# Latent attention with experts: rotary queries of two heads in one score operand

**Trace summary.** The page is one execution under the profiler, slowest core; times in us unless marked ns, Lnnn a source line. Parts: engine busy times, 40 slices in busy tenths (PEclk is TensorE's granted clock), DMA queues, the critical chain, the costliest instruction groups (busy, mean ns, idle before and its releaser), DMA issues. The chain is left out here.

```text
span 1997.2 us, 32077 instructions
## 1 busy us (share of the span) xinstructions
PE 1849.3 (93%) x9892; PEld 1598.4 (80%) x9893; DVE 1069.0 (54%) x2524; ACT 632.1 (32%) x1475; POOL 864.0 (43%) x854
## 2 busy tenths in 40 slices
PE   5879998999899998999959999999799999999990
PEld 4368887888788887888847888888699999999990
DVE  2657786877767786877546744444422222222224
ACT  0234443544434443544321111111233233233320
POOL 1223333633344334633330156522745555566755
PEclk9989999999999999999969999999899999999996
DMA  9531120433023120423063144311544444446987
GB/s 294 191 116 33 59 105 17 125 98 140 17 88 104 67 105 17 125 76 140 1 231 134 47 152 143 134 63 19 184 166 152 140 168 168 137 155 195 216 181 181
DMA packets 113435, 243.70 MB, mean 122 GB/s; under 512 B 23081, under 2 KB 41385, under 8 KB 110142
## 3 DMA queue, kind: packets, MB, share of 16 engines
q1 hardware_dynamic: 85768, 158.35, 23.8%
q0 software_dynamic: 18880, 74.72, 12.9%
q10 hardware_dynamic: 8698, 9.51, 1.6%
HBM read 177.24 MB, written 86.93 MB: 132 GB/s over the span
## 5 line engine op out<-in xcount | busy, mean ns | idle before, releaser
L65 PE MATMUL ps_routed<-wt_hi,h_tile_hi 128*128 x632 | 211.6, 335 | 5.1 <-DVE h_tile_lo L2208 5.1
L67 PE MATMUL ps_routed<-wt_hi,h_tile_lo 128*128 x632 | 205.0, 324 | 0.0
L66 PE MATMUL ps_routed<-wt_lo,h_tile_hi 128*128 x632 | 204.3, 323 | 0.0
L682 POOL TENSOR_TENSOR qr_lo<-qr_full,qr_hi 128x512 fp32r<-128x512 f32 x64 | 83.4, 1303 | 254.5 <-DVE qr_hi L1207 254.5
L798 ACT ACTIVATE pt_hi<-ps_attn 128x128 fp32r<-128x128 f32 (+3 forms) x256 | 108.9, 439 | 248.6 <-PE ps_attn L977 247.1
L804 ACT ACTIVATE probs<-ps_attn,nmx 128x128 f32<-128x128 f32 (+3 forms) x256 | 134.2, 528 | 105.9 <-DVE nmx L1223 105.9
L688 POOL TENSOR_TENSOR xt<-xt,gated 128x512 f32<-128x512 f32 x64 | 82.2, 1289 | 193.8 <-DVE gated L1362 193.8
L2215 DVE SCALAR_TENSOR_TENSOR act<-ps_routed,slot_weight,silu 128x352 f32<-128x352 f32 x79 | 46.1, 584 | 216.7 <-PE ps_routed L67 216.7
L2079 POOL TENSOR_TENSOR wt_lo<-raw,wt_hi 128x704 fp32r<-128x704 f32 (+1 forms) x105 | 156.6, 1524 | 0.0
L65 PE MATMUL ps_shared<-h_hi,gu_hi 128*128 128x512 f32 x352 | 138.8, 394 | 13.3 <-POOL gu_lo L1589 13.3
L1196 DVE TENSOR_TENSOR pt_lo<-ps_attn,pt_hi 128x128 fp32r<-128x128 f32 (+3 forms) x256 | 123.6, 487 | 43.8 <-ACT pt_hi L798 41.7
(11 more groups left out here) (302 smaller groups left out, 5170.5 us busy)
## 6 DMA issues: line engine op xcount, KB each, us to landing
raw<-in_w_exp POOLq DMA_DIRECT2D x14, 2176.0 KB, 9.2
head_w_in<-scratch_head_w SPq DMA_DIRECT2D x64, 384.0 KB, 3.1
scratch_xs<-in_blank SPq DMA_DIRECT2D x16, 1320.0 KB, 6.6
rows_in<-scratch_xs SPq DMA_DIRECT2D x80, 256.0 KB, 2.8
scratch_xs<-y SPq DMA_DIRECT2D x79, 256.0 KB, 2.0
wmod<-in_wmod ACTq DMA_DIRECT2D x6, 1024.0 KB, 8.1
scratch_head_w<-head_w SPq DMA_DIRECT2D x16, 384.0 KB, 2.8
raw<-in_w_sgu SPq DMA_DIRECT2D x5, 1024.0 KB, 5.3
```

The costliest lines, as they stand in the source:

```text
L65: nc.tensor.matmul(out, w_hi, x_hi, start=start, stop=False)
L66: nc.tensor.matmul(out, w_hi, x_lo, start=False, stop=False)
L67: return nc.tensor.matmul(out, w_lo, x_hi, start=False, stop=stop)
L682: nc.gpsimd.tensor_tensor(qr_lo[:, par, :], qr_full[:, :], r32(qr_hi[:, par, :]), ALU.subtract).then_inc(qr_lo_ready, 1)
```

**Old kernel.**

- median of 3 runs: 1996.36 us (1994.16 to 1998.2)
- profiled execution: 1999.02 us, span 1997.2 us
- TensorE busy: 1849.3 us (93%)
- VectorE, ScalarE, GpSimd busy: 1069.0 (54%), 632.1 (32%), 864.0 us (43%)
- mean granted TensorE clock: 0.969
- ScalarE exponential of a score tile, mean of the four widths: 528 ns
- context to its high part, ScalarE, 512 wide: 600 ns
- score matmuls: 135.0 to about 981 us

**Task.**

```python
q_latent = x @ wq_down
q_content = (q_latent @ wq_up).reshape(b, l, NH, HD)
q_rope = apply_rope((q_latent @ wq_rope).reshape(b, l, NH, RD))
kv_latent = x @ wkv_down
k_content, v = kv_latent @ wk_up, kv_latent @ wv_up        # per head
k_rope = apply_rope(x @ wk_rope)                           # one for all heads
scores = (concat(q_content, q_rope) . concat(k_content, k_rope)) / sqrt(HD + RD)
attn = softmax(where(causal, scores, -inf))
out = (attn . v).reshape(b, l, NH * HD) @ wo
# apply_rope(x) = x * cos + concat(-x2, x1) * sin
...
x = x + ga * attention(layernorm(x) * (1 + ca) + sa)
x = x + gb * (experts and shared expert)(layernorm(x) * (1 + cb) + sb)
```

**Change tried.** The rope weights of two heads are stored side by side as a pair, so that one group of five matmuls projects the rope queries of two heads, in steps 2 and 4 of a group of four, two heads ahead. VectorE multiplies the result with cosine and with sine (the latter in two products that swap the partition halves) and adds them up. GpSimd makes the low part. Four DMAs on the SyncE queue move halves of the low part across, so that one operand of 128 rows holds high and low part of one head; a score tile's rope part is then two matmuls (with the keys' high and low part) and not three. The keys' rotation takes one projection and not two. In plain steps ScalarE scales the two wide probability tiles, which VectorE did, and does so ahead of the context's high part; one reciprocal serves both. The first step of a batch makes the content scores of all tiles before the rope parts.

```diff
-SLOTS = 6
-DOWN = 5 * P
+SLOTS = 3
+PAIRS = NH // 2
+DOWN = 4 * P
 SHARED = [2, 2, 2, 2, 2, 1]
...
+        def pair_ahead(b, k, j):
+            return at_head(b, k) + 2 - j % 2, 0 if j in (2, 3) else 1
...
+            def move_pair(b, pair):
+                n = b * NH + 2 * pair
+                sp.wait_ge(rope_ready, 3 * n + 6)
+                sp.wait_ge(rope_low_ready, 2 * n + 4)
+                for part in range(2):
+                    for half in range(2):
+                        src = half * RD + part * RD // 2
+                        dst = half * RD + (1 - part) * RD // 2
+                        sp.dma_start(r32(qr[dst:dst + RD // 2, pair % 2, part, :]),
+                                     r32(qr_lo[src:src + RD // 2, :])).then_inc(rope_moved, 16)
...
-            def rope_low(b, k, par):
-                n = at_head(b, k)
-                pool.wait_ge(qr_hi_ready, n + 1)
-                nc.gpsimd.tensor_tensor(qr_lo[:, par, :], qr_full[:, :], r32(qr_hi[:, par, :]),
-                                        ALU.subtract).then_inc(qr_lo_ready, 1)
+            def rope_low(n, par):
+                hold(pool, rope_ready, 3 * n + 4, passed)
+                nc.gpsimd.tensor_tensor(qr_c[:, :], qr_c[:, :], r32(qr[:, par, 0, :]), ALU.subtract).then_inc(
+                    rope_low_ready, 2)
+                hold(pool, rope_low_ready, 2 * n + 2, passed)
+                if not isinstance(n, int) or n > 0:
+                    hold(pool, rope_moved, 32 * n, passed)
+                nc.gpsimd.tensor_tensor(qr_lo[:, :], qr_c[:, :], qr_s[:, :], ALU.add).then_inc(rope_low_ready, 2)
 
...
+                if j % 2 == 1 and not last:
+                    rope_low(*pair_ahead(b, k, j))
...
+            def rope_copy(n, par):
+                act.wait_ge(rope_ready, 3 * n + 4)
+                nc.scalar.activation(qr[:, par, 1, :], r32(qr[:, par, 0, :]), ACT.Copy).then_inc(rope_ready, 2)
...
+            def normalize(b, k, par, i):
+                act.wait_ge(rsum_ready, at_head(b, k) * TT + TT)
+                nc.scalar.activation(probs[:, par, i, 0:(i + 1) * P], probs[:, par, i, 0:(i + 1) * P], ACT.Copy,
+                                     scale=rsum[:, par, i:i + 1]).then_inc(probs_ready, 1)
...
+                probs_high(b, k - 1, 0)
+                probs_high(b, k - 1, 1)
+                exps(b, k, cur, 0)
+                if j % 2 == 1 and not last:
+                    rope_copy(*pair_ahead(b, k, j))
                 exps(b, k, cur, 1)
                 if rows_of is not None:
                     take_logits(rows_of, j - 1)
-                if not first:
-                    probs_high(b, k - 1, 2)
-                    probs_high(b, k - 1, 3)
+                probs_high(b, k - 1, 2)
+                probs_high(b, k - 1, 3)
                 if not last:
                     query_high(b, k + 1, new)
                 elif coming:
...
                     h_high(coming, 1)
                 exps(b, k, cur, 2)
                 exps(b, k, cur, 3)
-                if not first:
-                    context_high(b, k, j)
+                normalize(b, k, cur, 2)
+                normalize(b, k, cur, 3)
+                context_high(b, k, j)
...
+            def score_content(b, k, par, i, first):
                 n = at_head(b, k)
                 if i == 0:
                     after(pe, qc_lo_ready, n + 1)
-                    after(pe, qr_lo_ready, n + 1)
-
                 if first and i == 0:
                     pe.wait_ge(lat_lo, b * 4 + 3)
-                    pe.wait_ge(kr_ready, 2 * b + 2)
                 if first and i == TT - 1:
                     pe.wait_ge(lat_lo, b * 4 + 4)
                 after(pe, exp_done, n * TT if first else n * TT + (i + 1 - TT))
-                out = ps[:, S0 + i, 0:WIDTH[i]]
                 q, keys = slice(i * P, (i + 1) * P), slice(0, WIDTH[i])
-                three(nc, out, qc_hi[:, par, q], qc_lo[:, par, q], kv_hi[:, keys], kv_lo[:, keys], True, False)
-                three(nc, out, qr_hi[:, par, q], qr_lo[:, par, q], kr_hi[:, keys], kr_lo[:, keys], False,
-                      True).then_inc(scores_mm, 1)
+                three(nc, ps[:, S0 + i, 0:WIDTH[i]], qc_hi[:, par, q], qc_lo[:, par, q], kv_hi[:, keys], kv_lo[:, keys],
+                      True, False)
+
+            def score_rope(b, k, j, i, first):
+                n = at_head(b, k)
+                if i == 0:
+                    pe.wait_ge(rope_moved, 32 * (n - j % 2) + 64)
+                if first and i == 0:
+                    pe.wait_ge(kr_ready, 2 * b + 2)
+                out, q = ps[:, S0 + i, 0:WIDTH[i]], qr[:, 1 if j in (2, 3) else 0, j % 2, i * P:(i + 1) * P]
+                nc.tensor.matmul(out, q, kr_hi[:, 0:WIDTH[i]], start=False, stop=False)
+                nc.tensor.matmul(out, q, kr_lo[:, 0:WIDTH[i]], start=False, stop=True).then_inc(scores_mm, 1)
+
+            def score(b, k, j, par, i):
+                score_content(b, k, par, i, False)
+                score_rope(b, k, j, i, False)
...
-                    rope_query(b, k + 1, new)
+                if j % 2 == 0 and not ending:
+                    rope_query(*pair_ahead(b, k, j))
+                if first:
+                    score_content(b, k, cur, 0, True)
+                    turn_values(b)
+                    score_content(b, k, cur, 1, True)
+                    score_content(b, k, cur, 2, True)
+                    content_query(b, k + 1, new)
+                    score_content(b, k, cur, 3, True)
+                    for i in range(TT):
+                        score_rope(b, k, j, i, True)
+                    return
...
+                turn_probs(b, k - 1, old, 0)
+                score(b, k, j, cur, 1)
+                turn_probs(b, k - 1, old, 1)
+                score(b, k, j, cur, 2)
                 if rows_of is not None:
                     router(rows_of, j - 1)
-                if not first:
-                    turn_probs(b, k - 1, old, 1)
-                score(b, k, cur, 2, first)
-                if not first:
-                    turn_probs(b, k - 1, old, 2)
-                    turn_probs(b, k - 1, old, 3)
+                turn_probs(b, k - 1, old, 2)
+                turn_probs(b, k - 1, old, 3)
                 if not last:
                     if rows_of is not None:
                         pe.wait_ge(logits_ready, rows_of * TT + j)
                     content_query(b, k + 1, new)
-                score(b, k, cur, 3, first)
-                if not first:
-                    context(b, k - 1)
+                score(b, k, j, cur, 3)
+                context(b, k - 1)
...
+            def rotate(src, by_cos, by_sin, ready):
+                nc.vector.tensor_tensor(by_cos, src, t["rope_c"][:, :], ALU.mult).then_inc(ready, 1)
+                for out, other in ((slice(0, RD), slice(RD, P)), (slice(RD, P), slice(0, RD))):
+                    nc.vector.tensor_tensor(by_sin[out], src[other], t["rope_s"][out, :], ALU.mult).then_inc(ready, 1)
...
-            def rope_full(b, k):
-                n = at_head(b, k)
-                dve.wait_ge(qr_mm, n + 1)
-                after(dve, qr_lo_ready, n)
-                nc.vector.tensor_tensor(qr_full[:, :], ps[:, QRP, :], t["rope_q"][:, :], ALU.mult).then_inc(
-                    qr_full_ready, 1)
-
-            def rope_high(b, k, par):
-                after(dve, qr_full_ready, at_head(b, k) + 1)
-                nc.vector.tensor_copy(qr_hi[:, par, :], qr_full[:, :]).then_inc(qr_hi_ready, 1)
+            def rope_turned(n, par):
+                dve.wait_ge(qr_mm, n + 2)
+                if not isinstance(n, int) or n > 0:
+                    dve.wait_ge(rope_low_ready, 2 * n)
+                    dve.wait_ge(rope_ready, 3 * n)
+                rotate(ps[:, QRP, :], qr_c[:, :], qr_s[:, :], rope_ready)
+
+            def rope_high(n, par):
+                dve.wait_ge(rope_ready, 3 * n + 3)
+                nc.vector.tensor_tensor(qr[:, par, 0, :], qr_c[:, :], qr_s[:, :], ALU.add).then_inc(rope_ready, 1)
...
+            def invert_wide(b, k, par):
+                after(dve, exp_done, at_head(b, k) * TT + TT)
+                nc.vector.reciprocal(rsum[:, par, 2:TT], sums[:, par, 2:TT]).then_inc(rsum_ready, 2)
...
+                turning = j % 2 == 0 and not ending
+                if first:
+                    rope_turned(*pair_ahead(b, k, j))
+                    values_low(b)
+                    query_low(b, k + 1, new)
+                    maxima(b, k, cur, 0)
+                    maxima(b, k, cur, 1)
+                    invert(b, k, cur, 0)
+                    normalize(b, k, cur, 0)
+                    maxima(b, k, cur, 2)
+                    invert(b, k, cur, 1)
+                    normalize(b, k, cur, 1)
+                    maxima(b, k, cur, 3)
+                    rope_high(*pair_ahead(b, k, j))
+                    for i in (2, 3):
+                        invert(b, k, cur, i)
+                        normalize(b, k, cur, i)
```

(181 more changed lines are left out.)

77 lines of the change are left out of this document (35 added, 42 removed).

**Predicted.** TensorE was taken to bound attention; 88 us of matmuls removed, 82 us of context waits, 20 us of smaller waits, 6 us less set-up and 4 us of clock summed to +12 us, 2008 us, range 1958 to 2045.

**After the run.** New time over old: 1.0487, so slower.

The changed kernel takes 2095.56 us (median; 2085.81 to 2100.82), the kernel before 1997.28 us in the same comparison: 1.0487 times as long, 95% interval 1.0446 to 1.0529. That is 98 us slower, where I had forecast 12 us slower and a range that ended at 2045 us. The profiled execution spans 2092.8 us.

What follows compares the result with a forecast made beforehand.

Steps and rivals of the forecast that it cites:

- TensorE bounds attention and loses 88 us of matmuls: Attention: projections and score passes off TensorE save 77 us over 64 heads, 48 key projection matmuls 11 us more.
- 6 us more from a shorter set-up: Set-up: its shortening was forecast to take 6 us off the kernel.
- The rest of the chip fits under it: Attention: TensorE runs matmuls end to end, and the other engines' work fits within that time.
- the context's low part comes 6.8 us after score tile 3 and TensorE wants it 3.4 us after: Step following one with the rotation: low part there after 6.8 us, TensorE at tile 1's turn after 3.4 us.
- the terms that the forecast named for the 6.8 us: VectorE's 0.2, 1.2, 0.6, rotation 1.9, reciprocals 0.2; ScalarE's scaling 1.1, copy 0.6; VectorE's low part 0.7 us.
- TensorE stands 24 times for 3.4 us, 82 us: Waits for the context's low part: about 3.4 us, six times in a batch, 24 in all, giving back 82 us.
- smaller waits add 20 us: Behind the long waits: tile 3's turn and a batch's start with its DMA moves add 20 us.
- the first scores come sooner: Start of attention: the prediction gives only a shorter set-up, 6 us off, with no separate figure for first scores.
- the clock costs 4 us: TensorE's granted clock: 0.72 after a stretch busy for 3.74 of 6 us; 4 us allowed for that.

Runs made afterwards that it cites:

- the kernel with both edits: Changed kernel with VectorE's rope rotation back at its old place and ScalarE's context high-part copy ahead of the wide-tile scaling: 2005.93 us, 1.0033 to 1.0067 of before.

**Why the prediction was wrong.**

The cause of the outcome: ScalarE's new order copies a context's high part only after it has scaled two probability tiles, and the scaling waits for reciprocals that stand behind 2 us of rotation in VectorE's queue. TensorE can't go on without the context's low part, and stands idle for 2.8 to 3.3 us in each of the 24 steps behind a rotation; behind most of these waits its clock is halved besides. With the copy ahead of the scaling, and nothing else changed, the kernel took 2015.26 instead of 2095.56 us.

A count from one matmul's start to the next divides TensorE's time in attention. Matmul work is each matmul at its usual distance in the kernel before (0.227 us for 512 columns, 0.176 for 384, 0.119 for 256); what goes beyond it belongs to a wait where the trace has one, else to the clock where the granted clock was below 1.00, else to the rest. In us:

| kernel | matmul work | waits | clock | rest | length |
|---|---|---|---|---|---|
| before | 822 | 27 | 6 | 13 | 868 |
| changed | 728 | 164 | 55 | 17 | 964 |
| changed, with the rotation ahead | 729 | 160 | 24 | 17 | 931 |
| changed, with long waits filled by unused matmuls | 786 | 111 | 24 | 19 | 939 |
| changed, with the copy ahead of the scaling | 730 | 117 | 18 | 19 | 885 |

So -94 of matmul work, +137 of waits, +49 for the clock and +4 of rest make the 96 us by which the profiled execution became longer. The forecast had -88 - 6, 82 + 20 and 4.

- That TensorE bounds attention and loses 88 us of matmuls, with 6 us more from a shorter set-up: as matmul work this is right, 94 us. The 464 matmuls are gone. But they could not be had as time. With rotation and copy both ahead, waits for the context were 4 us, and the kernel still took 2005.93 us, 0.5% more than before, with TensorE idle for 99 us, mostly waiting for VectorE's low parts of turned tiles (48 us) and of the query (27 us). "The rest of the chip fits under it" was true only at the old length of a step.
- That the context's low part comes 6.8 us after score tile 3 and TensorE wants it 3.4 us after: right, with some luck. The trace has 6.66 and 3.56 us. But the terms that the forecast named for the 6.8 us add up to 6.5 us.
- That TensorE stands 24 times for 3.4 us, 82 us: right in size. Waits for the context's low part rose from 3.0 to 87.6 us, and 24 long ones make 76 us of that.
- That smaller waits add 20 us: too low. Recorded idle time of TensorE in attention rose by 124 us in all, 42 us besides the 82, and from start to start it is 137 us, 55 besides the 82. Waits for the values' low part in the first step of a batch, 14.2 us, were one that I had not seen: VectorE's rotation stands ahead of it there, and itself waits for GpSimd's low part of the pair before (7.1 us in 4 waits). The moves by DMA, which I had named here, held up a weight load for 1.4 us in 4 waits.
- That the first scores come sooner: the first score matmul starts at 126.7 and not at 135.0 us, but it is a content part, which no longer waits for the keys' rotation. The four first score tiles are complete at 136.94 and not at 140.67 us, 3.7 us sooner.
- That the clock costs 4 us: this is the step that failed. The forecast priced each wait almost only at its own length. Behind a wait of 3.24 us the granted clock was 0.50 for 5 us, and 12 matmuls ran 0.43 us apart, which is 12 times 0.2, 2.4 us more. The granted clock was at 0.50 for a time behind 18 of the 24 long waits. Over attention the clock's share rose by 49 us, from 6 to 55. Two runs show that this was time of the kernel: filling 21 of the waits with useless matmuls took 31 us off the clock's share and 27 us off the kernel; moving the rotation ahead took the same 31 us off it and only 4 us off the waits, and the kernel became 35 us shorter.

So the miss of 86 us (98 measured, 12 forecast) is 45 us of clock and 35 us of waits, with 4 us of rest and about 2 us by which the medians differ more than the profiled executions.

The Trainium skill, "TensorE: Matmul & The Clock Gate", section "Part 1: The HAM clock gate", says that the array's clock is 1.2 GHz when TensorE is idle and 2.4 GHz when it is busy, and gives 426.7 and 215.7 ns between starts for 512 columns at the two levels. The trace has 0.43 us at a granted clock of 0.50, which agrees, and 0.227 us at 1.00, 5% more than the page's figure.

What stays open: why the clock stayed at 1.00 behind 6 of the 24 long waits, and whether the kernel with both edits would be faster than before without the waits at a batch's start. No run shows either.

**What to carry to other kernels.**

When work goes from one engine to another, look at what stands behind it in the new queue: a copy that had been ready for 3 us waited for two scalings whose result was needed later. Price a wait of TensorE of 3 us, repeated in every second step, at its length and for the slow stretch behind it: here 49 us of clock came with 137 us of waits. Several waits of 1 us with nearly the same sum cost less: with the rotation ahead the waits were 160 and not 164 us, and the clock's share 24 and not 55 us. And before counting matmuls as time gained, take the step at its new length and lay the other engines' chain into it.

**What the runs showed of the hardware.**

Twelve matmuls of 512 columns added at a wait made the kernel faster (2068.88 against 2095.56 us), 27 us over 21 places, or 1.3 us a place. The 24 waits of 2.8 to 3.3 us did not act alike: the granted clock behind them was 0.50 in 18 cases and stayed at 1.00 in 6.

VectorE's products over 64 partitions and 512 columns took as long as those over 128 (689 and 680 ns mean), so swapping the halves in two products costs twice one. In the kernel with both edits a scaling over 256 columns took 1.40 us where 0.35 is usual, beside a GpSimd sum. Timeline of all engines there:

```profile
205.84 1.28 POOL L721 TENSOR_TENSOR qr_lo<-qr_c,qr_s 128x512 fp32r<-128x512 f32 x1 [0.34 <-POOL qr_c L716]
...
205.87 1.40 DVE L1311 TENSOR_SCALAR probs<-probs,rsum 128x256 f32<-128x256 f32 x1
```

VectorE's end is 0.15 us after GpSimd's. The Trainium skill, "SBUF — State Buffer", section "Who interferes with whom", says that a VectorE `tensor_scalar` in a 2-port mode and a GpSimd operation share a pair of ports, and that whichever issues first holds them for the whole instruction, while the other is blocked. These two rows agree: GpSimd's sum starts 0.03 us before the scaling, and the scaling ends just behind it.
